# Low halves of the weights: four GpSimd subtractions of 128x512 in place of one of 128x2048

**Profiler page.** One profiled execution on the slowest core, in us unless ns is written; L12 is line 12 of the kernel. 1 busy time (PEld: TensorE's weight loads), 2 busy tenths in 40 slices (PEclk: granted clock), 3 DMA queues, 4 the chain that ended last, 5 costly groups with the idle time before them and its releaser, 6 DMA issues.

```text
span 288.2 us, 4734 instructions; the slowest of 8 cores (278.5 to 288.2 us)
## 1 busy us (share of the span) xinstructions
PE 228.6 (79%) x1955; PEld 163.5 (57%) x1955; DVE 195.9 (68%) x322; ACT 72.7 (25%) x117; POOL 116.2 (40%) x76
## 2 busy tenths in 40 slices
PE   7391799999789971969197879828983997999895
PEld 5391799996334431448065666528562956655552
DVE  1624525856789999469968365994998867655294
ACT  2111102109715500013011754201002112232450
POOL 8800014971492774079704224640891090000000
PEclk9688699999979995799958989995996999999999
DMA  3999999999862480399996121811970000000000
GB/s 101 318 266 222 347 317 327 346 339 332 343 250 98 150 313 24 123 366 339 248 327 239 27 121 58 306 80 35 365 330 0 2 0 2 2 2 0 1 2 36
DMA packets 9924, 51.20 MB, mean 178 GB/s; under 512 B 1606, under 2 KB 2632, under 8 KB 4392
## 3 DMA queue, kind: packets, MB, share of 16 engines
q1 hardware_dynamic: 9224, 48.46, 49.5%
q10 hardware_dynamic: 432, 1.57, 1.7%
q0 software_dynamic: 240, 0.79, 1.4%
HBM read 50.55 MB, written 0.26 MB: 176 GB/s over the span
## 4 chain that ended last, share of the span: by engine, by line
PE 48%; DVE 39%; issue 8%; DMA 2%; ACT 2%; DVEq 0%; SPq 0%
PE psum L480 10%; PE psum L499 9%; DVE ternary L1159 6%; PE psum L655 4%; DVE X L1350 4%; PE psum L491 4%; DVE small L1095 3%; PE psum L464 3%; PE psum L836 2%; PE psum L565 2%; PE psum L862 2%; DVE scratch L1278 2%; PE psum L517 2%; DMA win<-in_gamma 2%; DVE scratch L1391 2%
## 5 line engine op out<-in xcount | busy, mean ns | idle before, releaser
L1603 POOL TENSOR_TENSOR low<-ring 128x2048 bf16<-128x2048 f32 x20 | 76.8, 3848 | 105.8 <-DMA ring<-in_weights 65.9
L517 PE MATMUL psum<-ident 128*128 128x256 bf16 x295 | 39.2, 296 | 1.6 <-POOLq L1569 1.6
L517 PEld LDWEIGHTS psum<-ident 128*128 128x128 bf16 x295 | 31.0, 106 | 9.8 <-issue 1.8
L499 PE MATMUL psum<-yTf,ring 128*128 128x128 f32 x192 | 25.7, 299 | 8.4 <-issue 7.6
L499 PEld LDWEIGHTS psum<-yTf,ring 128*128 128x128 f32 x192 | 25.1, 214 | 9.0 <-issue 8.9
L480 PE MATMUL psum<-yT,ring 128*128 128x128 bf16 x320 | 21.5, 227 | 2.3 <-ACT yT L870 2.3
L870 ACT ACTIVATE scratch<-psum 128x512 bf16<-128x512 f32 (+4 forms) x23 | 12.2, 540 | 43.7 <-PE psum L464 12.8
L480 PEld LDWEIGHTS psum<-yT,ring 128*128 128x128 bf16 x320 | 19.9, 102 | 3.6 <-issue 3.1
L1603 POOL TENSOR_TENSOR scratch<-ring 128x2048 bf16<-128x2048 f32 x4 | 16.8, 4192 | 9.6 <-DMA ring<-in_weights 9.6
L617 PE MATMUL psum<-scratch 100*128 100x512 f32 x32 | 17.3, 635 | 0.0
L655 PE MATMUL psum<-scratch,oT 128*128 128x512 f32 x16 | 9.5, 761 | 7.5 <-DVE oT L1284 7.5
(11 more groups left out here) (220 smaller groups left out, 430.9 us busy)
## 6 DMA issues: line engine op xcount, KB each, us to landing
ring<-in_weights SPq DMA_DIRECT2D x36, 1024.0 KB, 11.2
scratch<-in_weights SPq DMA_DIRECT2D x6, 1024.0 KB, 14.9
scratch<-in_ctx SPq DMA_DIRECT2D x2, 800.0 KB
scratch<-in_ctx_t SPq DMA_DIRECT2D x2, 800.0 KB, 21.9
rows<-in_rows ACTq DMA_DIRECT2D x1, 1024.0 KB, 5.3
scratch<-in_mu ACTq DMA_DIRECT2D x2, 256.0 KB, 13.7
X<-in_x SPq DMA_DIRECT2D x1, 256.0 KB, 3.3
win<-in_gamma SPq DMA_DIRECT2D x1, 256.0 KB, 6.2
```

What stands on the lines that cost most here:

```text
L499: ins = pe.matmul(bank[:, m * P:(m + 1) * P], whole(key)[:, k, m * P:(m + 1) * P], yTf[:, k, :], start=k == 0, stop=k == KC - 1)
L517: pe.matmul(bank[:, 0:2 * P], still[:, 0:P], still, start=True, stop=True)
L1603: pool.tensor_tensor(low_of(unit), whole(unit), high_of(unit), ALU.subtract).then_inc(pool_low, 1)
```

**Old kernel.**

| | before |
|---|---|
| time, median of 3 runs (lowest to highest) | 292.6 us (292.2 to 294.57) |
| span of the profiled execution, slowest core (core 4) | 288.2 us |
| spans of all cores | 278.5 to 288.2 us |
| TensorE busy (matmul) | 228.6 us, 79% |
| VectorE busy | 195.9 us, 68% |
| GpSimd busy | 116.2 us, 40% |
| L1603, low<-ring, 20 subtractions, mean of one | 3848 ns |
| idle before them, of it for the weights to arrive | 105.8 us, 65.9 us |
| chain that ended last: TensorE, VectorE | 48%, 39% |

**Task.**

```python
q = (xn @ Wq)
h = xn @ Wff1
...
out = out + jax.nn.silu(gate) * a @ Wff2
...
r = jax.nn.sigmoid(jnp.einsum('btc,dc->btd', xr, W_r))
k = jnp.einsum('btc,dc->btd', xk, W_k)
```

**Patch.** One instruction over the four 512-wide rows of a unit becomes four, one for each row. The waits ahead of them are as before, and only the last of the four raises `pool_low`.

```diff
                     wait_loaded(pool, unit)
-                    pool.tensor_tensor(low_of(unit), whole(unit), high_of(unit), ALU.subtract).then_inc(pool_low, 1)
+                    for k in range(KC):
+                        ins = pool.tensor_tensor(low_of(unit)[:, k], whole(unit)[:, k], high_of(unit)[:, k], ALU.subtract)
+                    ins.then_inc(pool_low, 1)
```

**After the run.** The edit saved 3.0% of the run time.

The changed kernel takes 284.21 us (median of 5 runs, 283.65 to 286.8). Against the kernel before, timed beside it, the ratio is 0.970, 95% interval 0.965 to 0.975: about 3% faster.

What follows compares the result with a forecast made beforehand. The prediction took the chain to be lengthened by VectorE steps held up behind GpSimd's subtractions; 292.6 less 11 us gained on the slowest core plus 1 us price gave 282.6, predicted as 283 us, range 274 to 298.

Steps and rivals of the forecast that it cites:

- That GpSimd lets VectorE in at inner piece boundaries: Where VectorE chain steps run beside GpSimd's subtractions: four pieces offer VectorE an entry after about 1 us instead of 3.6.
- the 1.5 us each that I took: VectorE waits of about 2.7 us behind a subtraction each give back some 1.5; half a dozen give 9 us.
- That L1350 gets back 10 us because of the pieces under it: X L1350, 11.92 us behind three subtractions in a row, returns about 10 us if inner boundaries let VectorE in.
- The case that I had given for the other side: Ready GpSimd instructions follow without letting VectorE in: nothing returned, chain waits grow 0.75 us, about 297 us; slower-by-over-1% chance 0.30.
- That other cores hold L1350 less than the slowest: Other cores hold L1350 less and span about 8 us less already, so the gain was taken as 11 us, not 19.
- That the price is 0.75 us a unit, and about 1 us of it on the chain: Three more pieces cost GpSimd 0.75 us a unit, 19 us for 25, mostly idle time; about 1 us reaches the chain.
- The sum: Whole kernel: 292.6 - 11 + 1 = 282.6 us, predicted as 283.
- the 0.25 us that a 128x128 subtraction of 0.46 us had suggested: Fixed time of each GpSimd subtraction, about 0.25 us, from 128x128 at 0.46 us and 128x2048 at 3.60.

**Why the prediction was nearly right in its time and wrong in some of its steps.**

**The main cause.** The kernel got faster since a VectorE instruction that GpSimd's subtraction holds up now waits for the end of a 1 us piece instead of a 3.6 us subtraction. Most of what is shown of it lies in the token-mixing stage. There the product L1415 and the 128x2 subtraction L1424 waited for a whole subtraction on every core, the threshold L1159 on five, and L1430, which adds the stage's result to X, on three. The waits shrink with the piece: L1415 took 3.48 us with whole units, 1.76 with halves of 128x1024 (on six of eight cores) and 0.91 with quarters, L1424 3.25, 1.55 and 0.70. From the start of L1415 to the statistics of the next norm it took 13.6 to 14.3 us on every core before, 11.3 (median) with halves, and 6.8 to 7.8 after. With only the five units around that stage in pieces it took 6.8 to 7.2 us, and the kernel 0.979 of the time before; with halves of all units the kernel took 0.980. With all units in quarters the ratio was 0.970 and, timed again, 0.959. What this has beyond the five units' is argued from stretches of the traces, not measured alone: 1 to 3 us between the first two norms, and no core that is held 11.9 us in L1350, the addition of a bias row to X.

The Trainium skill, "SBUF — State Buffer", section "SBUF: two separate sides", describes the way VectorE and GpSimd share as a lock that one instruction holds to its end while the other blocks. By that rule of the Trainium skill, the waits should shrink with the piece, and the trace agrees: L1415 went from 3.48 us to 0.91.

**That GpSimd lets VectorE in at inner piece boundaries.** Right in the token-mixing and window stages and in the norms. The waits in the token mixing gave back more than the 1.5 us each that I took: L1415 and L1424 2.6 each, L1430 2.2.

**That L1350 gets back 10 us because of the pieces under it.** This is the step that failed in its mechanism. L1350 did fall from 11.92 to 0.68 us on the slowest core, but not for that reason. With only the three units that run over it in pieces, it took 13.13 and 13.20 us on two cores, past all the inner boundaries, and the kernel was no faster than before (1.013). With exactly those three left whole and all else in pieces it took at most 1.45 us and the kernel 0.956. What goes with its escape is its start. Small operations of the norm ahead now get through between the pieces of the subtraction ahead of three indirect gathers on GpSimd, so on the slowest core L1350 starts 2.87 us after that unit's end instead of 3.22, which is 0.08 us into the last gather instead of 0.31. From 0.08 us its 0.68 us fit in before the next subtraction starts, 0.97 us after the gather's start; from 0.31 us they would end 0.02 to 0.03 us behind its start, and of four such starts in all traces two got through and two were shut out. That this shift is the reason is read from the traces; no run cut that one unit alone. The case that I had given for the other side, a ready subtraction that follows without letting VectorE in, was right for this one place: the row of subtractions behind the gathers, which closed to L1391, a product in the softmax, as well (4.17 us on core 4 after).

**That other cores hold L1350 less than the slowest.** This reading of the trace before was wrong: cores 1 and 3 held it 11.86 us too, and spanned 285.6 and 285.9 us against 288.2. How many cores are held varies from one execution to the next of the same instructions up to that point: three before, two with only the three units cut, and none with only the five units cut.

**That the price is 0.75 us a unit, and about 1 us of it on the chain.** The first was too high, 0.43 us measured (4.03 for 3.60). The second was too low, for a reason that I hadn't seen: in a run of small dependent VectorE instructions, each one waits for a piece. L1095 and L1099 are four such steps of a norm, and L1114 applies it. The timeline of VectorE in the norm behind the token mixing, before (core 4), when the subtraction was already over:

```profile
192.66 0.22 DVE L1095 SCALAR_TENSOR_TENSOR small<-small 128x1 f32<-128x1 f32 x1
192.92 0.16 DVE L1099 SCALAR_TENSOR_TENSOR small<-small 128x1 f32<-128x1 f32 x1
...
193.56 0.55 DVE L1114 TENSOR_SCALAR ybuf<-X,small 128x512 f32<-128x512 f32 x1
```

and after (core 7), when the quicker stage reaches the norm while GpSimd still subtracts:

```profile
182.84 0.43 DVE L1095 SCALAR_TENSOR_TENSOR small<-small 128x1 f32<-128x1 f32 x1
183.31 0.96 DVE L1099 SCALAR_TENSOR_TENSOR small<-small 128x1 f32<-128x1 f32 x1
184.31 0.96 DVE L1095 SCALAR_TENSOR_TENSOR small<-small 128x1 f32<-128x1 f32 x1
185.31 0.96 DVE L1099 SCALAR_TENSOR_TENSOR small<-small 128x1 f32<-128x1 f32 x1
186.31 1.23 DVE L1114 TENSOR_SCALAR ybuf<-X,small 128x512 f32<-128x512 f32 x1
```

The five took 1.3 us (0.22, 0.16, 0.22, 0.16, 0.55) and take 4.5: 3.2 us of the gain is given back here, which is the 3 us by which the window attention stage grew. From the start of this norm's statistics to the end of L1114 it took 2.89 us on every core before and 6.13 to 6.14 on seven cores after (4.60 on core 3), while the rest of the stage stayed at 37.8 to 39.7 and 36.7 to 39.8 us. In the next norm the four small ones wait either way: 2.9 us with one wait for a whole unit (2.38 + 0.16 + 0.22 + 0.16), 3.1 us with three waits for pieces (0.99 + 0.96 + 0.96 + 0.16).

**The sum.** 283 was forecast and 284.2 measured. The terms were others, so that they add up so closely is in part luck: I had the L1350 stall as the largest and a small price; measured were 6 to 8 us in token mixing (medians over the cores), the L1350 stalls of 11.2 us on three cores only, and 3 us given back.

**What to carry to other kernels.**

Where a GpSimd instruction of several microseconds holds up short VectorE steps of the critical chain, cut it: here pieces of 1 us cost 12% more GpSimd time and took half of a 13.8 us stretch away. Keep it from overlapping runs of small dependent VectorE instructions, since each pays a whole piece. A long stall may depend on when two engines meet, to a quarter of a microsecond; cut only the instructions that run over it to find out whether they are its cause.

**What the runs showed of the hardware that was not expected.**

- Subtractions that follow indirect gathers without a gap shut a waiting VectorE instruction out over their boundaries: 11.9 us over three whole units, 12.27 over six halves, 13.2 over twelve quarters. Where GpSimd stood idle for 0.6 to 1.0 us between two of them, the wait ended there (4.29 us on core 7 before); on one core an instruction got in at the row's last boundary without such a gap. By the rule of the Trainium skill told above ("SBUF — State Buffer", section "SBUF: two separate sides"), that one instruction holds the way to its end, the wait would be over at the first boundary; in such a row it wasn't, and the measurement decides. With the gathers behind the row, the longest wait was under 1 us (1.61 us with the instruction's own 0.69). Why gathers do this stays open: no run varied their number or the time between them and the row.
- Four pieces of 128x512 took GpSimd 4.03 us, two of 128x1024 3.74, one of 128x2048 3.60: about 0.14 us for each further instruction, less than the 0.25 us that a 128x128 subtraction of 0.46 us had suggested.
- The granted TensorE clock of one and the same program was 0.84 to 0.85 on six cores in one execution, with 0.81 held from 40 to 120 us (core 7), and 0.91 to 0.94 on all cores in another. The ratio to the kernel before was 0.970 with the first and 0.959 with the second.
